# Entering the gate products: first two units interleaved, output products of the next chunk one unit earlier, third output bank from chunk 1 on

### What does this kernel compute?

```python
x = x + attention(_gn(x))                    # einsums w_in, w_qk; softmax with relative bias; w_out
# second stage, with x of shape (4, 64, 64, 1024):
u = _gn(x)                                   # group norm over 32 groups of the last axis
gate = sigmoid(einsum('bcnd,ed->bcne', u, W) + b)
gated = u * gate
x = x + where(abs(gated) < threshold, 0.0, gated)
```

### What was edited?

The output products of chunk 0 use two banks in turn, of chunk 1 and later three. The first two units run side by side, block by block: for each k, products with GH as soon as it is there, products with GL one block later, and the output product of block k+2 between them. Own transposes move to other banks. Products on constants (`idle_products`, written to unused banks) are added. ScalarE splits the own parts 2 and 3 behind the normalisation of chunk 0. In chunk 0, VectorE's `x1` stand two blocks ahead instead of four. From chunk 1 on, output product, `x1`, normalisation and rest of a block stand one unit earlier; unit 2 holds the products of four blocks.

```diff
@@ -52,6 +52,7 @@
 DVE_J = tuple(j for j in range(TB) if j not in POOL_J)
 ENGINES = 5
 YBUFS = 4
+FIRST = 2
 UNITS = NCH * TB
 PIECES = UNITS + 1
 SW = 32 + 2 * NH
@@ -370,6 +371,19 @@
             else:
                 eng.wait_ge(lo_done, h * len(DVE_J) + DVE_J.index(j) + 1)
+        OWN_PAIR = (2, 6)
+
+        def wait_u_head(eng, k):
+
+            if k % 2 == 0:
+                eng.wait_ge(gh_rdy, k // 2 + 1)
+            else:
+                eng.wait_ge(gh_act, k // 2 + 1)
+
+        def out_bank(n):
+
+            return bank(4 + n % 2) if n < TB else bank(4 + n % 3)
+
         def wait_u_rest(eng, cc, k):
             if cc == 0 and k % 2 == 0:
@@ -790,7 +804,7 @@
             pe.wait_ge(o_done, 2 * NH)
             for b in range(CB // 2):
                 for k in range(TB):
-                    mm = pe.transpose(bank(2 * b + k // 4)[:, (k % 4) * P:(k % 4 + 1) * P],
+                    mm = pe.transpose(bank(OWN_PAIR[b] + k // 4)[:, (k % 4) * P:(k % 4 + 1) * P],
                                       xrT[:, k, b * P:(b + 1) * P], ident)
                 mm.then_inc(own_rdy, 1)
@@ -801,41 +815,66 @@
                     pe.wait_ge(os_lo, 1)
                 elif k == 0:
                     pe.wait_ge(on_ld[cc - 1], 6 * 16)
-                if n >= 3:
+                if n == TB:
+                    pe.wait_ge(os_lo, NCH)
+                if n >= TB:
                     pe.wait_ge(x1_done, n - 2)
+                elif n >= 2:
+                    pe.wait_ge(x1_done, n - 1)
                 if cc:
                     if n == TB:
                         pe.wait_ge(kn_rdy, 3)
                     for r in range(2):
-                        mm = pe.matmul(bank(4 + n % 3)[:, r * CH // 2:(r + 1) * CH // 2], oN[2 * (cc - 1) + r][:, k * P:(k + 1) * P],
+                        mm = pe.matmul(out_bank(n)[:, r * CH // 2:(r + 1) * CH // 2], oN[2 * (cc - 1) + r][:, k * P:(k + 1) * P],
                                        KN[:, :, :].rearrange("p f c -> p (f c)"), start=True, stop=True)
                     mm.then_inc(op_rdy, 1)
                     return
                 for l, part in enumerate((KH, KL)):
-                    mm = pe.matmul(bank(4 + n % 3), oS[:, cc, k * P:(k + 1) * P], part[:, :, :].rearrange("p f c -> p (f c)"),
+                    mm = pe.matmul(out_bank(n), oS[:, cc, k * P:(k + 1) * P], part[:, :, :].rearrange("p f c -> p (f c)"),
                                    start=l == 0, stop=l == 1)
                 mm.then_inc(op_rdy, 1)
-            idle_products(bank(5), 1)
+            idle_products(bank(5), 2)
             pe.wait_ge(mom_rdy, 2)
-            pe.matmul(bank(7)[:, 0:2 * TB], gavg, mom[:, :, :].rearrange("p a k -> p (a k)"),
+            pe.matmul(bank(0)[:, 0:2 * TB], gavg, mom[:, :, :].rearrange("p a k -> p (a k)"),
                       start=True, stop=True).then_inc(gm_rdy, 1)
-            for k in range(TB):
-                outproj(0, k)
-
-
-            for n in range(PIECES):
+            idle_products(bank(1), 1)
+            outproj(0, 0)
+            outproj(0, 1)
+            idle_products(bank(1), 4)
+            def first_units(k, l, wp, gp):
+
+                for e in range(FIRST):
+                    mm = pe.matmul(bank(e), wp[:, k, e * P:(e + 1) * P], gp[0][:, k, :],
+                                   start=(k == 0 and l == 0), stop=(k == TB - 1 and l == 2))
+                    if k == TB - 1 and l == 2:
+                        mm.then_inc(mm_rdy, 1)
+
+            for k in range(TB + 1):
+                if k + 2 < TB:
+                    outproj(0, k + 2)
+                if k < TB:
+                    wait_u_head(pe, k)
+                    first_units(k, 0, WH, GH)
+                    first_units(k, 1, WL, GH)
+                if k:
+                    wait_u_rest(pe, 0, k - 1)
+                    first_units(k - 1, 2, WH, GL)
+
+            for n in range(FIRST, PIECES):
                 cc, e, a, z = piece(n)
                 s = cc % 2
                 if n >= 4:
                     pe.wait_ge(gate_rdy, n - 3)
-                elif n % 2 == 0:
-
-                    pe.wait_ge(os_lo, n + 2)
+                elif n == 2:
+
+                    pe.wait_ge(os_lo, 2)
                 for k in range(TB):
-                    if k == TB // 2 and cc + 1 < NCH:
-                        outproj(cc + 1, e)
+                    if n == FIRST and k >= TB - 2 - FIRST:
+                        outproj(1, k - TB + 2 + FIRST)
+                    elif k == TB // 2 and FIRST < n < UNITS - TB - 1:
+                        outproj((n + 1) // TB + 1, (n + 1) % TB)
                     if e == 0:
                         wait_u_rest(pe, cc, k)
                     for l, (wp, gp) in enumerate(((WH, GH), (WH, GL), (WL, GH))):
@@ -978,10 +1017,14 @@
             for h in range(NH):
                 head(h - 1 if h else None, h, h + 1 if h < NH - 1 else None)
             load_table(ACT.Sqrt)
-            for cc in range(NCH):
+            def own_head(cc):
+
                 rows = slice(64 * (cc % 2), 64 * (cc % 2) + 64)
                 act.wait_ge(own_rdy, cc // 2 + 1)
-                nc.scalar.activation(oS[rows, cc, :], pair(2 * (cc // 2))[rows, :], ACT.Copy).then_inc(os_hi, 1)
+                nc.scalar.activation(oS[rows, cc, :], pair(OWN_PAIR[cc // 2])[rows, :], ACT.Copy).then_inc(os_hi, 1)
+
+            own_head(0)
+            own_head(1)
             act.wait_ge(var_rdy, 2)
             nc.scalar.activation(tiny[:, 1, :], tiny[:, 0, :], ACT.Sqrt).then_inc(root_rdy, 1)
@@ -1002,10 +1045,13 @@
             act.wait_ge(norm_rdy, 1)
             for k in range(TB):
                 normalise(0, k)
+            own_head(2)
+            own_head(3)
+            normalise(1, 0)
             for n in range(PIECES):
                 cc, e, a, z = piece(n)
-                if cc + 1 < NCH:
-                    normalise(cc + 1, e)
+                if n + 1 < UNITS - TB:
+                    normalise((n + 1) // TB + 1, (n + 1) % TB)
                 act.wait_ge(mm_rdy, n + 1)
                 if n >= 2:
                     act.wait_ge(gd_rdy, n - 1)
@@ -1085,10 +1131,11 @@
             for k in range(1, TB, 2):
                 rest(0, k)
+            rest(1, 0)
             for n in range(PIECES - 1):
                 cc, e, a, z = piece(n)
-                if cc + 1 < NCH:
-                    rest(cc + 1, e)
+                if n + 1 < UNITS - TB:
+                    rest((n + 1) // TB + 1, (n + 1) % TB)
                 pool.wait_ge(th_rdy, n + 1)
                 if n >= YBUFS:
                     pool.wait_ge(stored[n % YBUFS], 16 * (n // YBUFS))
@@ -1337,7 +1384,7 @@
                 rows, rest = ((slice(64 * r, 64 * r + 64)) for r in (cc % 2, 1 - cc % 2))
                 dve.wait_ge(os_hi, cc + 1)
-                nc.vector.tensor_tensor(oS[rest, cc, :], pair(2 * (cc // 2))[rows, :], oS[rows, cc, :],
+                nc.vector.tensor_tensor(oS[rest, cc, :], pair(OWN_PAIR[cc // 2])[rows, :], oS[rows, cc, :],
                                         ALU.subtract).then_inc(os_lo, 1)
             own_rest(0)
@@ -1348,11 +1395,11 @@
                 if n == 0:
                     dve.wait_ge(xo_ld, 16 * TB)
                 dve.wait_ge(op_rdy, n + 1)
-                nc.vector.scalar_tensor_tensor(out=cols, in0=bank(4 + n % 3), scalar=1.0 / WO_UP, in1=cols,
+                nc.vector.scalar_tensor_tensor(out=cols, in0=out_bank(n), scalar=1.0 / WO_UP, in1=cols,
                                                op0=ALU.mult, op1=ALU.add).then_inc(x1_done, 1)
             dve.wait_ge(gm_rdy, 2)
-            step(nc.vector.scalar_tensor_tensor(out=gm[:, :, :], in0=bank(7)[:, 0:2 * TB].rearrange("p (a k) -> p a k", a=2),
+            step(nc.vector.scalar_tensor_tensor(out=gm[:, :, :], in0=bank(0)[:, 0:2 * TB].rearrange("p (a k) -> p a k", a=2),
                                                 scalar=1.0 / TOK, in1=first[:, :, :], op0=ALU.mult, op1=ALU.add))
             finish_norm(1, gm, lambda: x1(0, 0)).then_inc(norm_rdy, 1)
@@ -1364,24 +1411,25 @@
                     dve.wait_ge(mm_rdy, (cc - 1) * TB)
                 nc.vector.tensor_copy(GH[cc % 2][:, k, :], U[cc % 2][:, k, :]).then_inc(gh_rdy, 1)
-            for k in range(1, 4):
-                x1(0, k)
-                if k == 2:
-                    own_rest(1)
+            x1(0, 1)
             for k in range(TB):
                 if k % 2 == 0:
                     head_part(0, k)
                     dve.wait_ge(gh_rdy, k // 2 + 1)
                     nc.vector.tensor_tensor(GL[0][:, k, :], U[0][:, k, :], GH[0][:, k, :], ALU.subtract).then_inc(gl_dve, 1)
-                if k + 4 < TB:
-                    x1(0, k + 4)
+                if k + 2 < TB:
+                    x1(0, k + 2)
+                if k == 4:
+                    own_rest(1)
             for cc in range(2, NCH):
                 own_rest(cc)
+            x1(1, 0)
+            head_part(1, 0)
```

(6 more changed lines are left out.)

### What does the profiler show before the change?

The page is one execution under the profiler, slowest core; times in us unless marked ns, Lnnn a source line. Parts: engine busy times, 40 slices in busy tenths (PEclk is TensorE's granted clock), DMA queues, the critical chain, the costliest instruction groups (busy, mean ns, idle before and its releaser), DMA issues.

```text
span 504.7 us, 9849 instructions; the slowest of 8 cores (501.7 to 504.7 us)
## 1 busy us (share of the span) xinstructions
PE 464.1 (92%) x4004; PEld 255.4 (51%) x4004; DVE 356.9 (71%) x534; ACT 309.5 (61%) x451; POOL 160.8 (32%) x128
## 2 busy tenths in 40 slices
PE   0799879889999999999999998699999999999995
PEld 0333346445666656565656676144444444444444
DVE  1688677999898989898989379986666544443233
ACT  3469846878888888887879756934343433433222
POOL 0000043515151515151515112135454444443222
PEclk9889979999999999999999999799999999999999
DMA  8999926000606050504030720112111111111111
GB/s 222 345 321 322 323 72 118 3 7 2 170 2 169 4 170 2 157 18 87 1 79 3 245 91 1 31 46 80 43 49 57 42 63 43 42 63 42 63 43 64
DMA packets 22845, 46.76 MB, mean 93 GB/s; under 512 B 8768, under 2 KB 11328, under 8 KB 21776
## 3 DMA queue, kind: packets, MB, share of 16 engines
q1 hardware_dynamic: 22800, 46.13, 30.4%
HBM read 34.93 MB, written 8.42 MB: 86 GB/s over the span
## 4 chain that ended last, share of the span: by engine, by line
PE 67%; DVE 20%; ACT 7%; issue 3%; DMA 2%; SPq 0%; DVEq 0%; ACTq 0%
PE ps L842 32%; PE ps L616 7%; DVE area L1254 6%; PE ps L566 4%; ACT area L963 3%; PE ps L645 3%; DVE mxp L1237 3%; PE ps L571 3%; PE ps L712 2%; PE ps L553 2%; DMA xT<-x 2%; ACT area L955 2%; PE ps L689 2%; PE ps L720 2%; PE ps L688 2%
## 5 line engine op out<-in xcount | busy, mean ns | idle before, releaser
L842 PE MATMUL ps<-area,WH 128*128 128x512 f16 (+1 forms) x528 | 153.6, 374 | 0.5 <-DVE area L1375 0.5
L842 PE MATMUL ps<-area,WL 128*128 128x512 f16 (+1 forms) x264 | 98.6, 373 | 0.0
L1038 POOL TENSOR_TENSOR area<-area 128x1024 f16<-128x1024 f32 x24 | 51.7, 2154 | 135.4 <-ACT area L963 135.4
L1237 DVE TENSOR_REDUCE mxp<-ps 128x1 f32<-128x512 f32 x128 | 79.7, 679 | 2.8 <-PE ps L649 2.2
L842 PEld LDWEIGHTS ps<-area,WH 128*128 128x128 f16 x528 | 51.7, 98 | 55.6 <-issue 1.1
L963 ACT ACTIVATE area<-area 128x1024 f16<-128x1024 f32 x64 | 67.6, 1057 | 17.5 <-PE ps L720 16.1
L955 ACT ACTIVATE area<-ps 128x512 f32<-128x512 f32 x128 | 69.0, 587 | 10.0 <-PE ps L693 4.6
L1254 DVE TENSOR_TENSOR area<-area 128x1024 f16<-128x1024 f32 x40 | 57.7, 1441 | 14.8 <-ACT area L963 13.6
L1095 POOL TENSOR_TENSOR yT<-xrT,xT 128x512 f32<-128x512 f32 (+1 forms) x32 | 40.0, 1251 | 80.8 <-DVE xrT L1391 80.8
L1389 DVE TENSOR_TENSOR xrT<-area,yT 128x512 f32<-128x512 f32 (+1 forms) x33 | 34.3, 1038 | 39.6 <-ACT yT L1012 38.3
L645 PE MATMUL ps<-area 112*128 112x512 f16 x128 | 48.0, 381 | 2.3 <-DVE mxp L1237 1.2
(11 more groups left out here) (170 smaller groups left out, 770.7 us busy)
## 6 DMA issues: line engine op xcount, KB each, us to landing
xT<-x SPq DMA_DIRECT2D x16, 1024.0 KB, 15.9
xT<-x_own SPq DMA_DIRECT2D x8, 1024.0 KB, 7.9
out<-yT SPq DMA_DIRECT2D x31, 256.0 KB, 2.4
xT<-W SPq DMA_DIRECT2D x8, 512.0 KB, 5.4
WL<-w_qk SPq DMA_DIRECT2D x1, 1792.0 KB, 22.9
area<-bias_vectors SPq DMA_DIRECT2D x16, 96.0 KB, 3.9
area<-area SPq DMA_DIRECT2D x24, 64.0 KB, 2.4
area<-bias_vectors SPq DMA_DIRECT2D x16, 48.0 KB, 6.1
```

The lines of the kernel that those rows point to most:

```text
L842: mm = pe.matmul(bank(n % 4)[:, 0:z - a], wp[:, k, e * P:(e + 1) * P], gp[s][:, k, a:z], start=(k == 0 and l == 0), stop=(k == TB - 1 and ...
L1038: nc.gpsimd.tensor_tensor(Plo[j % 2], P32[j % 2], Phi[j % 2], ALU.subtract).then_inc(lo_pool, 1)
L1237: nc.vector.tensor_reduce(mxp[:, i, half:half + 1], MB, AX.X, ALU.max).then_inc(m_free, 1)
```

### What were the times without the change?

| what | number |
|---|---|
| profiled execution | 506.46 us, span of core 0 504.7 us |
| spans of the 8 cores | 501.7 to 504.7 us |
| TensorE busy | 464.1 us, 92% of the span |
| VectorE, ScalarE, GpSimd busy | 356.9, 309.5, 160.8 us |
| chain that ended last | PE 67%, DVE 20%, ACT 7%; gate products L842 alone 32% |
| first output product of chunk 0 starts | 318.12 us |
| output products (L815) waiting for x1 (L1351) | 2.7 us in 2 waits |
| output products (L815) waiting for the split (L1340) | 0.9 us in 1 wait |
| gate products waiting for the rest GL (L1375) | 0.5 us in 1 wait |
| TensorE waits from 345 us to the end | none |
| products on constants (L553) ahead of the moments | two in 1.53 us, one in 0.81 us |

### What was predicted before the run?

TensorE was taken to set the end, waiting for nothing behind 345 us. A gain of 4.1 us on the way in, less a new wait of about 1.2 us at unit 8, gave net 2.9 us: 503.4 us, range 501.8 to 506.0.

### Faster or slower?

Change in run time: -0.55%.

The changed kernel took 505.74 us against 508.39 us of the kernel before (medians of 20 runs each). The ratio is 0.9945, 95% interval 0.9925 to 0.9964: 0.55% faster, 2.8 us with an interval of 1.8 to 3.8 us. The ratio leaves out the few runs in which the cores of a die ran at a lower clock throughout and took some per cent longer. The runs spread by more than the gain, because what comes ahead of the second stage (heads and softmax) ends at another time on every core. So the traces are compared from the start of the moments product (`gavg`, L821 before, L839 after) to the start of the last gate product, which leaves that part out.

| | median core | lowest to highest |
|---|---|---|
| before | 182.22 | 182.20 to 182.88 |
| after | 179.80 | 179.79 to 180.25 |

The account below looks back on a forecast made before the run.

Parts of the forecast that it names:

- The way in: Stretch ahead of unit 2, output products with units 0 and 1: ends near 334.6 instead of 339.1 us, gain 4.1 us.
- 60 matmuls of 0.216 us: Units 0 and 1 after the constants: 12 output and 48 gate matmuls take 13.0 us on TensorE, waits adding little.
- two output products still to do: Behind units 0 and 1: two output products of chunk 1 remain, 0.4 us taken off the gain.
- The new wait at unit 8: First unit of chunk 1: wants block 7's rest at about 372.3 us, ready at 373.5 us; wait about 1.2 us.
- VectorE's loop of 5.15 us a unit: Chunk 1: starts only at its first output product; x1 of block 1 near 339.4, block 7 near 370.2 us.
- the lower clock of the way in: Before the change, part of the way in ran at the lower clock: 0.58 granted between 318 and 320 us.
- the way to a slower time: Clock falls around 318 us: constants take twice 2.6 us, some 20 matmuls cost double; about 508 us, chance of slower 0.08.
- forecast net of 2.9 us: Whole kernel: saving on the way in less the new wait at unit 8, tail unchanged; 2.9 us, giving 503.4 us.

### Why was the prediction right, and what it missed?

The main cause of the outcome: before the change TensorE waited for VectorE's chain through the eight blocks of chunk 0 and then ran whole units behind it (a unit is the 24 gate matmuls of one output block; 8 units make a chunk). With units 0 and 1 side by side, the stretch in which that chain runs holds 24 more matmuls. From the moments product (the matmul with `gavg`) to the start of unit 2 it took 22.2 us before and 17.9 us after on core 0. The whole kernel went to 0.9945 of its time (0.9925 to 0.9964), about 2.8 us less; the distance, from the moments product to the last gate product, was 182.22 us before and 179.80 us after on the median core, 2.4 us less. The forecast was 503.4 us from 506.34 us, 2.9 us less. The saving came out; the absolute time of 505.74 us lies 2.3 us above the forecast, because the kernel before itself took 508.39 us over 20 runs and not the 506.34 us of the first three. That 505.74 us still lies below 506.0 us, the upper bound of the forecast, is in part luck.

- **The way in, forecast to save 4.1 us.** The forecast had 60 matmuls of 0.216 us from the end of the constants on, both units done 17.7 us behind the moments product. They were done after 17.9 us. The 0.2 us are a pause of 0.26 us for the head of block 6, behind a split on VectorE that the forecast did not count; with that split two blocks earlier (and the first products of chunk 1 one block earlier) the pair ended after 17.66 us. On core 0 the saving, less two output products still to do, was 3.9 us (22.2 - 17.9 - 0.4). On core 1 it was 3.6 us, since there unit 2 had begun 22.0 us behind the moments product before the change. With the loss of 1.2 us below, the 3.6 us give the 2.4 us of the median core; the forecast took core 0, whose start of unit 2 was 0.24 us later than core 1's. With one unit instead of two in this stretch, all else as in the change, the kernel took 1.0000 of the time before (0.9962 to 1.0039) and the distance was 182.5 us on six cores and 183.8 us on two: without the second unit nothing is gained.
- **The new wait at unit 8, forecast at 1.2 us.** Unit 8 is the first of chunk 1 and needs all eight blocks of that chunk. Confirmed: TensorE stood idle for 1.04 us on every core, and its starts were 1.4 us apart where 0.2 us is usual, a loss of 1.2 us. The reason given, that VectorE's loop of 5.15 us a unit begins only with the first output product of chunk 1, also held. With these products one block earlier and the split moved as said, the loop began 0.9 us earlier (20.0 against 20.9 us behind the moments product on seven cores), the wait fell to 0.4 us and the distance by 0.9 us: 0.6 us of it from the wait and 0.25 us from the pause that the split had caused.
- **The clock.** This is the weak step. The forecast took 60 matmuls at full clock for granted. It named the lower clock of the way in, but gave it no term of its own among the gains, and treated the added products on constants (`idle_products`) only as a cost of 2.6 us (measured: 2.58 us, 317.55 to 320.13 us) and as the way to a slower time. For most cores they are a condition of the gain. Without them the granted clock fell to 0.50, the lower of its two levels (1.2 of 2.4 GHz), on six of eight cores after a stretch in which TensorE was a little over half busy, and these cores lost 2.0 us of the 2.4 us; two cores kept 1.00 and lost nothing. Yet with products on constants in the waits of the kernel before, and nothing else of the change, the clock stayed at 1.00 and nothing was gained (distance 182.22 us, ratio 1.0015, 0.9978 to 1.0052), since the waits for VectorE's rests (`GL`, the second f16 part of a block) grew to 1.5 us. So the clock alone pays nothing here, and the second unit with a fallen clock pays 0.4 us of 2.4 us. The slower time that the forecast feared, with the clock falling as before, did not come: with the constants in place all 8 cores were granted 1.00 through the way in. Its price does not follow from its own terms either: 2.6 us for the constants and 20 x 0.216 us for the matmuls make 503.4 + 2.6 + 4.3 = 510.3 us, and not 508 us. On the clock, "TensorE: Matmul & The Clock Gate" of the Trainium skill, Part 1, says that the throttled state is the default and activity releases it, and that 512 columns take 426.7 ns or 215.7 ns from start to start at the two levels; the traces agree on the two times, with 0.43 and 0.216 us.
- **The placing one unit earlier.** The forecast counted with it as given and put no price on leaving it out. Leaving it out cost 5.6 us: waits of 5.0 us at unit 8 instead of 1.0 us, and the rest mostly the clock, which had fallen within the wait of 4.3 us. The change would then have been slower than the kernel before (ratio 1.0047, 1.0019 to 1.0074).
- **Missed on core 0.** A wait of 0.3 us for the copies that feed the first output product of chunk 1; the other cores did not show it. It put the first product of chunk 1 off by 0.4 us. Core 0 thus gained 2.2 us (3.9 - 1.2 - 0.4, with rounding) and the median core 2.4 us, somewhat under the forecast net of 2.9 us; the timed runs allow both (1.8 to 3.8 us).

Part of why VectorE's rounds are 5.14 us long can be read off the trace after the change, core 0. Its gate product (L1437) takes 1.64 us when GpSimd's rest (L1129) runs at the same time, and 0.69 us near the end, when GpSimd has no rests to do:

```profile
366.48 1.15 POOL L1129 TENSOR_TENSOR area<-area 128x512 f16<-128x512 f32 x1 [0.64 <-DVE area L1412]
366.54 1.64 DVE L1437 TENSOR_TENSOR xrT<-area,yT 128x512 f32<-128x512 f32 x1
...
481.11 0.69 DVE L1437 TENSOR_TENSOR xrT<-area,yT 128x512 f32<-128x512 f32 x1 [3.04 <-ACT yT L1058]
```

"SBUF — State Buffer" of the Trainium skill, section "SBUF: two separate sides", says that VectorE with two inputs in SBUF and GpSimd take turns on a port pair that one of them holds for its whole instruction. By that rule VectorE waits until GpSimd ends at 367.63 us and then works; the trace agrees roughly, as VectorE ends 0.55 us behind GpSimd, where it takes 0.69 us alone. No run here took this apart. The round also holds two waits for ScalarE, of 0.88 and 0.70 us.

### What carries over to other kernels?

- Where TensorE follows a chain of another engine block by block, count what the chain takes and what TensorE has to do in it. If the chain is longer, work of a second output on the same inputs is cheap there: here 24 matmuls, 5.2 us, for 1.3 us. Keeping the clock up in the same stretch pays only if TensorE then has work that is ready.
- What is gained early is asked for early later. Follow the engine that feeds the next stage from its first start, at its own time per round, to the first consumer that needs everything: here six rounds of 5.14 us behind block 1, against TensorE's 5.4 us a unit, leave so little room that starting one unit later would have cost more (5.6 us) than the whole gain (2.4 us).

### What did the runs show of the hardware?

- With the products on constants left out, the clock fell on six cores and stayed on two, in one execution of the same program. Up to the fall the work and the waits of TensorE were the same (1.1 us busy in each 2 us, no wait above 0.92 us); so a stretch like this is a risk and not a fixed cost. It is visible as two clusters of the distance, 181.8 to 181.9 and 179.7 to 179.8 us, with nothing between.
- A lower clock cost nothing where TensorE waited for another engine anyway. In the kernel before, core 4 was granted 0.92 and core 1 0.84 over the 22 us behind the moments product, and their distances are 182.20 and 182.22 us. Core 3 was granted 0.84 too, but its low clock lasted further into the gate products (0.50 from 324 to 328 us and 0.65 to 330 us, its moments product being at 315.38 us), and its distance is 182.88 us.
- With the placing one unit earlier left out, the clock fell within a wait of 4.3 us in an otherwise full stretch and was 0.50 for the next matmuls. On core 0 they were back at 0.216 us apart 3.2 us behind the wait, on two cores only later. After the wait of 1.04 us with the whole change the matmuls stayed 0.216 us apart.
